# Weighted sums four chunks behind the scores, with five probability buffers and a bank-by-bank first sum

### What does this kernel compute?

```python
# x (32, 56, 256) text, ctx (32, 1500, 128) vision; 16 heads, 8 key/value heads of 128
q = layernorm(x) @ Wq;  k = ctx @ Wk;  v = ctx @ Wv        # k, v repeated for pairs of heads
scores = einsum('bhtd,bhsd->bhts', q, k) / sqrt(128)        # masked with -inf
attn = softmax(scores)
x = x + tanh(g_xattn) * (einsum('bhts,bhsd->bhtd', attn, v) @ Wo)
x = x + tanh(g_ffn) * moe(layernorm(x))                     # 8 experts, top 2, and a shared one
```

### What does the change do?

The weighted sums follow the scores by four chunks (before: three), and there are five probability buffers (before: four), numbered through a group of eight batches since twelve chunks are no multiple of five. The previous batch's last weighted sum therefore comes just before the scores of chunk 3 (before: chunk 2), both engines normalise at chunk 3, and a batch's own first weighted sum stands in the turn of chunk 4, behind the first "out" transposes (before: chunk 3, ahead of them). A weighted sum takes its tiles in the order 3, 4, 5, 0, 1, 2, 6; a batch's first one waits for VectorE ahead of tile 3, and for ScalarE only ahead of tile 0.

```diff
-NPB = 4
-LAG = 3
+O_ORDER = (3, 4, 5, 0, 1, 2, 6)
+NPB = 5
+LAG = 4
...
-                    nc.gpsimd.tensor_tensor(p_hl[0:SP, k % NPB, 1, :], p_f[0:SP, k % 2, :], p_hl[0:SP, k % NPB, 0, :],
+                    nc.gpsimd.tensor_tensor(p_hl[0:SP, (b % GB * NC + k) % NPB, 1, :], p_f[0:SP, k % 2, :], p_hl[0:SP, (b % GB * NC + k) % NPB, 0, :],
...
-                nc.scalar.activation(p_hl[0:SP, k % NPB, 0, :].rearrange("p (a n) -> p a n", a=2), scores,
+                nc.scalar.activation(p_hl[0:SP, (b % GB * NC + k) % NPB, 0, :].rearrange("p (a n) -> p a n", a=2), scores,
...
                     pe.wait_ge(split_done, b * 2 + 3)
                     if not first:
                         pe.wait_ge(o_ready, b)
+                hi, lo = p_hl[0:SP, (b % GB * NC + k) % NPB, 0, :], p_hl[0:SP, (b % GB * NC + k) % NPB, 1, :]
+                for t in O_ORDER:
+                    if t == O_ORDER[3] and k == 0 and not first:
                         pe.wait_ge(o_act, b)
-                hi, lo = p_hl[0:SP, k % NPB, 0, :], p_hl[0:SP, k % NPB, 1, :]
-                for t in range(NQ):
                     q = slice(t * 128, (t + 1) * 128)
...
-                    if t == 3:
+                    if t == O_ORDER[3]:
                         slot2()
                 mm.then_inc(summed, 1)
```

### What does the profiler show before the change?

How to read it: one execution, slowest core, us unless ns; L and a number is a source line. 1 busy time by engine, 2 the same in 40 slices (tenths; PEclk the granted TensorE clock), 3 DMA queues, 4 the chain that set the end, 5 groups by cost and what they waited for, 6 DMA issues and landing times.

```text
span 1661.4 us, 36032 instructions
## 1 busy us (share of the span) xinstructions
PE 1561.8 (94%) x15112; PEld 1170.3 (70%) x15112; DVE 1239.7 (75%) x2720; ACT 1000.2 (60%) x1437; POOL 924.1 (56%) x462
## 2 busy tenths in 40 slices
PE   6799999989999999998899999998989999999878
PEld 4377777765667777785567777777556777778645
DVE  5788888845788888863788888884478888887255
ACT  5677777763157777774317777776314777777321
POOL 0587887750048877783007777886102888778300
PEclk9799999999999999999999999999999999999979
DMA  9111111101011111111002111110100111110000
GB/s 319 54 53 43 62 48 58 47 12 42 1 37 51 56 52 43 43 43 54 1 1 65 43 43 44 62 48 20 53 1 23 44 62 52 58 43 2 1 1 12
DMA packets 33218, 74.61 MB, mean 45 GB/s; under 512 B 6688, under 2 KB 24320, under 8 KB 33056
## 3 DMA queue, kind: packets, MB, share of 16 engines
q1 hardware_dynamic: 27488, 66.80, 12.7%
q10 hardware_dynamic: 5568, 5.51, 1.2%
HBM read 70.46 MB, written 1.84 MB: 44 GB/s over the span
## 4 chain that ended last, share of the span: by engine, by line
PE 81%; DVE 11%; ACT 4%; issue 2%; DMA 1%; POOL 0%; POOLq 0%; DVEq 0%; SPq 0%
PE o_ps L1034 26%; PE sc_ps L1012 23%; PE sc_ps L935 15%; PE a_ps L986 7%; PE a_ps L935 4%; DVE sc_ps L766 2%; ACT p_f L501 2%; DVE xn L709 2%; PE a_ps L1000 1%; DVE o_f L746 1%; PE o_ps L986 1%; PE a_ps L990 1%; DVE q_all L698 1%; PE sc_ps L950 1%; DMA q_all<-in_wqT 1%
## 5 line engine op out<-in xcount | busy, mean ns | idle before, releaser
L412 POOL TENSOR_TENSOR p_hl<-p_f,p_hl 125x896 f16<-125x896 f32 x384 | 720.5, 1890 | 539.2 <-ACT p_f L501 538.8
L1034 PEld LDWEIGHTS o_ps<-keys,p_hl 125*128 125x128 f16 x9216 | 547.0, 97 | 81.1 <-POOL p_hl L412 21.1
L1034 PE MATMUL o_ps<-keys,p_hl 125*128 125x129 f16 (+4 forms) x9216 | 577.3, 213 | 11.6 <-ACT o_f L510 7.6
L1012 PE MATMUL sc_ps<-q_all,keys 128*125 128x448 f16 x2304 | 543.1, 356 | 14.7 <-ACT p_f L501 14.7
L766 DVE SCALAR_TENSOR_TENSOR sc_ps<-sc_ps,mask_c,shift_b 125x896 f32<-125x896 f32 x384 | 444.2, 1157 | 94.6 <-PE sc_ps L1012 82.7
L496 ACT ACTIVATE p_hl<-sc_ps 125x896 f16<-125x896 f32 x384 | 352.2, 917 | 263.5 <-DVE sc_ps L766 263.5
L709 DVE CUSTOM_DVE_ANT_0 xn<-a_ps,mask_b 128x500 f32<-128x500 f32 x609 | 395.2, 673 | 66.5 <-PE a_ps L986 43.6
L1012 PEld LDWEIGHTS sc_ps<-q_all,keys 128*125 128x125 f16 x2304 | 296.1, 137 | 124.5 <-ACT p_f L501 26.3
L501 ACT ACTIVATE p_f<-sc_ps 125x896 f32<-125x896 f32 x384 | 350.9, 914 | 0.0
L986 PE MATMUL a_ps<-keys,q_all 128*128 128x500 f16 x609 | 230.7, 380 | 6.9 <-DVE maxes L709 2.9
L610 ACT ACTIVATE p_f<-sc_ps 128x448 f32<-128x448 f32 x56 | 30.4, 543 | 209.8 <-PE sc_ps L935 209.8
(11 more groups left out here) (139 smaller groups left out, 1326.0 us busy)
## 6 DMA issues: line engine op xcount, KB each, us to landing
ct_f<-in_ctxT SPq DMA_DIRECT2D x32, 750.0 KB, 4.2
c_f<-in_ctx SPq DMA_DIRECT2D x32, 750.0 KB
mask_u<-in_maskT SPq DMA_DIRECT2D x32, 187.5 KB
q_all<-in_wqT SPq DMA_DIRECT2D x2, 1024.0 KB, 9.8
keys<-in_wo SPq DMA_DIRECT2D x2, 1024.0 KB, 10.7
p_f<-in_x ACTq DMA_DIRECT2D x4, 448.0 KB, 3.7
xg<-in_x ACTq DMA_DIRECT2D x4, 448.0 KB, 3.8
out<-xg ACTq DMA_DIRECT2D x4, 448.0 KB, 3.2
```

What stands on the lines that cost most here:

```text
L412: nc.gpsimd.tensor_tensor(p_hl[0:SP, k % NPB, 1, :], p_f[0:SP, k % 2, :], p_hl[0:SP, k % NPB, 0, :], ALU.subtract).then_inc(p_ready, 1)
L1012: mm = nc.tensor.matmul(sc_ps[k % 2][0:SP, a, 0:HALF], ct[u][kp][:, keys_k], q_all[:, b % GB, qp, a * HALF:(a + 1) * HALF], start=n_pass = ...
L1034: mm = nc.tensor.matmul(o_ps[:, bank, at:at + c1 - c0], p[:, q], cv[u][0:SP, k, c + c0:c + c1], start=k == 0 and t in (0, 3) and n == 0, s ...
```

### How fast was the old version?

| what | value |
|---|---|
| time, median of three runs | 1663.91 us (1663.62 to 1665.62) |
| the profiled execution, its own time | 1663.24 us |
| its span | 1661.4 us |
| PE busy | 1561.8 us (94%) |
| DVE busy | 1239.7 us (75%) |
| ACT busy | 1000.2 us (60%) |
| POOL busy | 924.1 us (56%) |
| chain that ended last | PE 81%, DVE 11%, ACT 4% |

### What happened to the run time?

The kernel now needs 1.2% more time.

The changed kernel took 1684.57 us (median of four runs, 1681.72 to 1689.99), the kernel before 1664.76 us beside it: 1.0122 times as long, with a 95% interval from 1.0095 to 1.015. The change made the kernel slower, by about 20 us.

A forecast was written before the change was run, and what follows sets the result against it. TensorE was taken to bound the kernel; 7.6 us for ScalarE's tiles plus 9 us for the exponential, with GpSimd and the groups' starts set at zero, made 16.6 us off: 1647.5 us, range 1638 to 1661.

The forecast's parts named there:

- three waits: TensorE's few waits in the batches, for the exponential, ScalarE's tiles and GpSimd; their sum, 26.3 us, is the most to win.
- ScalarE's normalised tiles: A batch's first weighted sum waits for these tiles, 24 times 0.3 us; the whole 7.6 us should go.
- GpSimd at the end of each group: The last sum of each group waits for GpSimd, 4.0 us; it goes, but is set against the groups' starts at zero.
- the 32-bit exponential: The scores of chunk 4 wait for chunk 2's exponential, which stood behind the normalising; 9 of 14.7 us should go.
- emptier start: Each group starts with one more chunk without a sum, where TensorE waits about 1 us for the exponentials, four times.
- the wait for ScalarE's tiles would go without the new order of tiles: At a batch's first sum, two sets of scores of 1.19 us and one more maximum product cover the 0.32 us.
- backlog of VectorE: VectorE's maxima and normalising keep the exponentials where they are, so the waits only move to later scores; leads to 1668 us.
- worst case: Waits only move to later scores and each group's start costs its whole missing sum, 1.26 us: 1668 us; slower 0.10.

### Why was the prediction wrong?

**The main cause.** A lag longer by one chunk moved a weighted sum, 1.26 us of TensorE's work, away from in front of the scores of chunk 2. It moved the normalising to chunk 3, and the batch's own first weighted sum from in front of the scores of chunk 4 to behind them. The products of maxima (TensorE's turns between the chunks that find the next batch's row maxima) kept their places. Two of them, in the scores of chunks 2 and 4, were now reached by TensorE before VectorE had read the earlier maxima out of the bank that they write: 0.64 and 1.04 us of waiting in each of the 24 batches that have a batch on either side in their group. Over the kernel the waits for maxima rose from 2.9 to 44.1 us, against 19.1 us of waits that went, and such a batch took 37.14 us for 36.14. That the lag with its fifth buffer does it was shown by the kernel with these two but the old order of tiles (1689.4 us, the same 44.1 us of waits for maxima). That the two places are the cause was shown by moving turns with lag and buffers kept: 1668.1 us with the one of chunk 2 placed later, 1662.8 us with the one of chunk 4 made in chunk 10 as well, beside 1664.6 us for the kernel before. These edits also moved VectorE's readings of those maxima. At chunk 2 the missing sum alone is shown to be the cause: putting just a weighted sum back in front of those scores, with VectorE's order unchanged, closed that hole and gave 1667.9 us. At chunk 4 the same closed the hole but opened others.

**What the prediction had right.** It expected TensorE to lose three waits: for ScalarE's normalised tiles, for GpSimd at the end of each group, and for the 32-bit exponential. The first two, 7.6 and 4.0 us, went whole. The third fell from 14.7 to 7.2 us, by 7.5 of the 9 us counted, but not evenly: in the 24 middle batches, where 0.42 us each had stood, it went whole, and in the first batch of each group a new one of 0.78 us came. The prediction foresaw that emptier start, put it at about 1 us a group, and set it against the wait for GpSimd. The traces bear that out: in the second to the fourth group the stretch over the first batch took 41.79 us for 41.78 before, although it holds one sum of 1.26 us less, so the start cost about its whole missing sum, 5.0 us over four groups, against the 4.0 us. It was also right that the wait for ScalarE's tiles would go without the new order of tiles: with the lag and buffers and the old order it is gone as well.

**The step that failed: new waits were left out.** The prediction listed the waits that TensorE had and asked how much of each would be covered. It did not go through TensorE's order after the change and ask, for each wait that cost nothing so far, what had covered it; new waits in the middle batches stood in its sum at nothing, and the runs showed 0.64 and 1.04 us in each. At chunk 2 this could be counted, by durations that are the same in both traces. From the rows of the shift (the row maxima laid out by TensorE, which VectorE copies and adds to the scores) to the third product of maxima, TensorE had before: three sums of 1.26 us, one set of scores of 1.19 us, two products of 0.21 us and the first two products of the next scores, 0.43 us; together 5.8 us. With the longer lag one of the three sums stands later, which leaves 4.6 us. The chain that it waits for stays as long as it was: on VectorE 1.17 us for the copies of the shift and 1.17 us for adding it, on ScalarE 0.7 us of the first exponential, 0.9 us of the second and 0.5 us for the mask, and 0.7 us for the first maximum, 5.1 us without the hand-overs between the engines and 5.5 us with them. So TensorE had been behind that chain by 0.3 us and was now ahead of it by 0.9 us. At chunk 4 the count is alike: from the start of the scores of chunk 3 TensorE had 1.96 us of work to the product of maxima that waits, and normalising, adding the shift and one maximum let it start only after 3.17 us. The prediction did name a backlog of VectorE, but as a cause for the old waits to stay; and its worst case, put at 1668 us, rested on an emptier start of each group (1.26 us each, which by its own terms makes 1669), not on new waits.

**A second fault: waits were added that lay on one chain.** The prediction counted 7.6 us for ScalarE's tiles and 9 us for the exponential as two gains, and took their sum, 16.6 us, off the time (which gives 1647.3 us where it wrote 1647.5). Of the 14.7 us it read as one wait, in the scores of chunk 4 behind the normalising, only 24 times 0.42 us stood there; the rest belonged to the first and last batches of the groups. In the kernel before, the waits for ScalarE's tiles and for the exponential were one delay, shown in two places: the order of tiles alone, without the lag, took the 7.6 us away, the wait for the exponential behind it grew from 14.7 to 23.5 us, and the time stayed (1665.4 us). The Trainium skill ("Perfetto Trace Analysis", section "Optimization Strategy") says to find the gaps of the engine and then to make what they depend on start sooner or complete faster. The runs agree: with the order of tiles alone a middle batch took 36.14 us as before, the exponential came no sooner, and waits of 0.32 and 0.42 us at a batch's start became one of 0.79 us.

**Why closing the holes does not give the forecast time either.** With both turns moved, a batch took 36.16 us, as before the change (36.14), and not less. The wait passed on to the transposes of the normalised output (0.28 us) and to the product of maxima in the scores of chunk 5 (0.37 us). With weighted sums in front of the scores of chunks 2 and 4 the holes closed as well, and waits of 0.34 us for ScalarE's tiles and 0.83 us for VectorE's copy of the output opened behind them; that kernel took 1678.1 us beside 1665.6 us for the kernel before. Around the change of batch VectorE and ScalarE do the normalising, the shift, the exponentials, a mask and the copies of the output in one fixed order, and in each of these kernels TensorE met that sequence at one place or another. Whether another order on those two engines would shorten it was not tried.

**Why a hole of 0.64 us costs 0.82 us.** Moving the one turn of chunk 2 won 0.81 us a batch where the trace records 0.64 us of waiting. The starts of the products tell why. Without a hole, here in the kernel before, a product of maxima starts 0.41 us after the two products of scores ahead of it, which is 0.16 us before their recorded end (start us, us, engine, work):

```profile
657.63 0.57 PE L1012 MATMUL sc_ps<-q_all,keys 128*125 128x448 f16 x2
658.04 0.37 PE L986 MATMUL a_ps<-keys,q_all 128*128 128x500 f16 x1
```

In the changed kernel the same two rows start at 665.01 and 666.24 us, 1.23 us apart: 0.82 us are lost, and the recorded idle time counts only from the recorded end. Measured from start to start the hole at chunk 4 is 1.21 us, and the two old waits of 0.32 and 0.42 us were 0.45 and 0.57 us. New less old is 1.01 us, the 1.00 us by which a middle batch grew.

### What carries over to other kernels?

Before you move a block of work in an engine's fixed order, write down for each wait near its old place what covers it, not only which waits the new place would remove: a wait that costs nothing has no row, and it is the one that appears. Do not add up waits that follow one another within a few microseconds; see first whether the later one's releaser would come any sooner once the earlier wait is gone. When a schedule has slots laid out beside the work that is moved, here the turns of maxima, the slots have to be laid out anew with it.

### What did the runs show of the hardware that was not expected?

The changed kernel spread wider than the one before, and its runs stand in the order of their mean granted TensorE clock: 1681.72 us at 0.984, 1684.40 at 0.982, 1684.74 at 0.982 and 1689.99 at 0.976. The kernel with the lag alone did the same, from 1681.3 us at 0.984 to 1692.15 at 0.974. That is about 1 us for each 0.001, 8.3 us in all in the changed kernel, beside a loss of 20. The loss itself is not the clock's: the kernel before ran at 0.975 to 0.978, and three of the four runs of the changed one stand above that. Where in those runs the clock differed isn't known; in the profiled ones of both kernels it falls where TensorE runs out of work around the end of a group, here in the kernel before (stretch, its length, busy us of each engine, and granted clock as PEclk, the third number from the end):

```profile
360.00:370.00 10.00, 7.37 (x28) 3.49 (x29) 5.15 (x18) 5.27 (x12) 0.00 (x0) 0.66 0.18 48
370.00:380.00 10.00, 10.00 (x58) 5.60 (x57) 1.16 (x2) 4.09 (x8) 6.01 (x2) 1.00 0.42 96
410.00:420.00 10.00, 5.47 (x26) 3.34 (x27) 8.18 (x21) 0.74 (x2) 0.00 (x0) 0.84 0.01 2
420.00:430.00 10.00, 10.00 (x55) 6.33 (x54) 5.44 (x15) 1.09 (x2) 0.00 (x0) 0.82 0.00 0
```

It was busy for 7.37 of 10 us in the first stretch and 5.47 of 10 in the third, and in these and the one behind the third the mean stands between the lower level (1.2 GHz) and the full one (2.4 GHz, 1.00). In both traces the clock was granted in full from 500 to 700 us, among the middle batches, so the 36.14 and 37.14 us are not touched by it.
